# A sorted mixture of experts on one core: rows that carry their token's number, results scattered to token order, gate logits in wide matmuls

## The chip, the cores and the metric

The program runs on one core of a Trainium2 chip. The engines that matter are TensorE (PE: matrix products), VectorE (DVE: elementwise work and reductions), ScalarE (ACT: activations), GpSimd (POOL: here mostly the indirect DMAs) and SyncE (SP: plain DMAs). Each engine works through its own instructions in order and waits on semaphores. The metric is device time in microseconds, as the median of several runs; lower is better.

## What is computed

A decoder layer on 16 x 256 tokens of 256 channels in float32: a gated delta-rule attention, a cross attention, and a feed-forward block, each followed by a layer norm. The change is in the feed-forward block, a mixture of eight experts, of which each token uses two, and a shared expert that every token uses:

```python
logits = xt @ gate_w.T                        # 4096 tokens, 8 experts
scores = softmax(logits)
_, indices = top_k(scores + gate_bias, 2)
weights = take_along_axis(scores, indices, 1)
y = sum over the two chosen e: weights[e] * ((silu(xt @ w1[e].T) * (xt @ w3[e].T)) @ w2[e].T)
z = (silu(xt @ sw1.T) * (xt @ sw3.T)) @ sw2.T
x = layernorm(xt + y + z)
```

## The kernel before

Three stages follow each other: `delta_stage`, `cross_stage` and `moe_stage`. Between them a result goes through device memory.

The mixture sorts its work. All 4096 tokens give 8192 pairs of a token and an expert. Each pair gets a slot in a scratch tensor `xd` in device memory, so that the slots of one expert lie together and each expert starts at a multiple of 128. With the rounding up, NX = 71 tiles of 128 slots hold every case. `cross_stage` fills `xd` with zeros ahead of time with one DMA (L1215), so that slots that stay unused hold zeros; that DMA stands on SP's queue between the weights and the next batch's loads (L1202).

`moe_stage` then goes through four stretches.

Routing: SP loads the tokens, channels on the partitions, in eight groups of 512 (L1583), and the weights. For each group TensorE computes the gate logits (`score`, L1618): the tokens of a block of 128 are the stationary operand, the gate's eight columns the moving one, so that the logits come out with tokens on the partitions. Then it transposes the group into token order (`turn`, L1630), two halves of four transposes, which ScalarE copies into `xtok` (L1792). When all eight groups are through, VectorE computes the softmax and the two best experts (`route`). TensorE goes on with the shared expert for the first four groups (`shared`, `up`, `down`; L1652, L1657, L1672). After the third projection it computes each pair's rank in its expert (`ranks`, L1638), and VectorE turns the ranks into slots (`place`).

Scatter: GpSimd sends each block of 128 tokens twice, once to its first expert's slots and once to the second's (L2025), 64 indirect DMAs in all. VectorE multiplies the shared expert's halves (`hidden`, L1905) and adds its result to the tokens (`add`, L1912) meanwhile.

Experts: when all scatters have landed and the early shared part is added, SP loads the 71 tiles one after another into a ring of four buffers (L1597). For each tile TensorE transposes it (L1691), multiplies by the tile's expert's w1 and w3 (L1703, L1708), transposes the hidden tile (L1720) and multiplies by w2 (L1728). VectorE copies the result to a ring of three (`y_copy`, L1976), and SP stores it to the scratch tensor `yd` in the order of the slots (L1605).

End: TensorE computes the shared expert for the other four groups. GpSimd gathers, for each block of 128 tokens, its two result rows from `yd` by slot (L2032), through a ring of three pairs of buffers, which come free as VectorE has added them. `finish` on VectorE adds both rows times their weights (L1924) and takes the statistics (L1928, L1932) of a group; `norm` on ScalarE gives the reciprocal deviation with two table loads around it (L1774 to L1779); `shifts` and `scale` write the group's result, which SP stores (L1608). The order of these is written out: the first `finish` stands behind the fourth projection of this stretch, the next ones behind every second (FIRST_FIN).

Of the kernel before, what the change touches and what calls it, by code (L numbers as in the profile page):

```python
# [29 lines left out]
P = 128  # L30
# [31 lines left out]
XB, YB, GB = 4, 3, 3  # L62
N_EARLY = 4
FIRST_FIN = 3

# [1044 lines left out]
def cross_stage(nc, hold, dr, x1_dram, x2_dram, xd, used):  # L1110

    with ExitStack() as ctx:
# [11 lines left out]
        zeros = sb("zeros", [P, D])  # L1124
# [71 lines left out]
        def _(sp):  # L1196
# [12 lines left out]
            def first():  # L1209
                sp.sem_inc(S["x2_stored"], 16)  # L1210
                load(0, 0)
                for t, n in ((wq, "xwqT"), (wk, "xwkT"), (wv, "xwvT"), (wo, "xwoT")):
                    sp.dma_start(t[:, :, :], dr[n]).then_inc(weights, 16)
                sp.wait_ge(zeros_set, 1)
                sp.dma_start(xd.rearrange("(n p) d -> p n d", p=P), zeros[:, :].unsqueeze(1).to_broadcast([P, NX, D])  # L1215
                             ).then_inc(zeroed, 16)
# [193 lines left out]
        def _(dve):  # L1410
# [62 lines left out]
            def first():  # L1473
                dve.memset(mean_w[:, :], 1.0 / D)
                dve.memset(eps_t[:, :], EPS).then_inc(consts, 1)
                dve.memset(zeros[:, :], 0.0).then_inc(zeros_set, 1)
                for n in range(8):
                    qk_copy(0, 0, n)
# [4 lines left out]
        def _(pool):  # L1483
            pool.memset(ident[:, :], 0.0).then_inc(made, 1)
# [7 lines left out]
def moe_stage(nc, hold, dr, x2_dram, xd, yd, out):  # L1492

    with ExitStack() as ctx:
# [3 lines left out]
        def psum(name, shape):  # L1498
# [19 lines left out]
        xtok = sb("xtok", [P, NS, D])  # L1518
# [31 lines left out]
        xgt = [xtok[:, XB + i, :].rearrange("p (k t) -> p k t", k=KT) for i in range(2)]  # L1550
        yx = [xtok[:, XB + 2 + i, :] for i in range(YB)]
# [3 lines left out]
        yo = xtok[:, 0:SUB, :]  # L1555

        names = ("g_full", "g_sub", "g_exp", "g", "masks", "ranks_full", "slots", "of_tiles", "t_full", "t_copied", "a_full", "b_full",
                 "silu", "hid_ready", "o_full", "o_added", "xt_full", "xt_copied", "xa_full", "xb_full", "xsilu",
                 "h_ready", "ht_full", "ht_copied", "y_full", "y_copied", "scattered", "added", "stats", "aggr",
# [19 lines left out]
        def _(sp):  # L1579
# [12 lines left out]
            def load(i):  # L1592
# [3 lines left out]
                wait(sp, "xt_full", i - XB + 1)  # L1596
                sp.dma_start(xg[i % XB], xd[i * P:(i + 1) * P, :]).then_inc(xg_loaded[i % XB], 16)  # L1597
# [167 lines left out]
        def _(act):  # L1765
# [24 lines left out]
            for n in range(2 * NG):  # L1790
                wait(act, "t_full", n + 1)
                act.activation(xtok[:, 2 * n:2 * n + 2, :], (ps_t, ps_o[1])[n % 2][:, :, :], ACT.Copy  # L1792
                               ).then_inc(S["t_copied"], 1)
            wait(act, "g_sub", 1)
            act.activation(g_e[:, :, :], g_e[:, :, :], ACT.Exp).then_inc(S["g_exp"], 1)
# [30 lines left out]
        def _(dve):  # L1826
# [81 lines left out]
            def add(k, half):  # L1908
                for s in (2 * half, 2 * half + 1):
                    wait(dve, "o_full", 2 * k + half + 1)  # L1910
                    wait(dve, "t_copied", 2 * NG)
                    dve.tensor_tensor(acc[k][:, s, :], xtok[:, k * SUB + s, :], ps_o[half][:, s % 2, :],  # L1912
                                      ALU.add).then_inc(S["o_added"], 1)

            def finish(g):

                wait(dve, "o_added", SUB * (g + 1))
                for s in range(SUB):
                    j = g * SUB + s
                    dve.wait_ge(gathered[j % GB], 32 * (j // GB + 1))  # L1920
                    for n in range(2):
                        if n:
                            wait(dve, "added", 2 * j + 1)
                        dve.scalar_tensor_tensor(acc[g][:, s, :], got[j % GB][n], wts[n][:, j:j + 1], acc[g][:, s, :],  # L1924
# [21 lines left out]
            dve.wait_ge(consts, 4)  # L1946
            dve.wait_ge(small, 32)
            route()
            for k in range(N_EARLY + 1):
                for it in range(IT):  # L1950
                    if k < N_EARLY:
                        hidden(k, it)
                        if (k, it) == (0, 2):
# [52 lines left out]
        def _(pool):  # L2006
# [8 lines left out]
            pool.wait_ge(made, 5)  # L2015
# [19 lines left out]


def decoder_layer(nc, dr, x1_dram, x2_dram, out):

    with ExitStack() as hold:
        xd = nc.dram_tensor("xd_scratch", (NX * P, D), F32).ap()  # L2040
        yd = nc.dram_tensor("yd_scratch", (NX * P, D), F32).ap()
# [60 lines left out]
```

## Time and profile before

| | us |
|---|---|
| median of three runs | 4543.1 |
| lowest, highest | 4530.3, 4544.34 |
| profiled execution | 4544.22 |
| its span, first to last instruction | 4542.5 |
| TensorE busy | 3966.6 (87%) |
| VectorE busy | 2703.9 (60%) |
| ScalarE busy | 1735.3 (38%) |
| GpSimd busy | 415.6 (9%) |

The feed-forward block takes the span from about 3842 us on. Busy shares are averages over all stages; what ends each stretch is read from that stretch. Granted clock means the share of full speed that TensorE was given: 1.0 is its 2.4 GHz level and 0.5 the 1.2 GHz one. Float32 matmuls appear as two passes each: a group x4 of one line is two matmuls.

### The profile page before, as it was taken

The page shows a single profiled execution, that of the slowest core. Times are in us where ns is not written, and L with a number is a line of the kernel's source. Part 1 is how long each engine was busy: PE and PEld are TensorE (multiplying, and loading weights), DVE is VectorE, ACT ScalarE, POOL GpSimd, SP SyncE. Part 2 cuts the span into 40 slices and gives each one's busy share as a digit, 9 for nine tenths or more (in the row PEclk, how much of TensorE's full clock was granted, in tenths as well). Part 3 has the DMA queues.
Part 4 walks back from the last instruction along what each step waited for, and adds up shares of the span by engine and source line. Part 5 has one row for each costly group of instructions (what it writes and reads, how often), then busy time and mean ns, then how long its engine had stood idle before and what let it go on. Part 6 is the DMA issues. An engine that isn't in the chain of part 4 may idle for free. (4 is left out here: it accounts for less than half of the span.)

```text
span 4542.5 us, 121318 instructions
## 1 busy us (share of the span) xinstructions
PE 3966.6 (87%) x50142; PEld 3044.9 (67%) x50142; DVE 2703.9 (60%) x6183; ACT 1735.3 (38%) x4067; POOL 415.6 (9%) x793
## 2 busy tenths in 40 slices
PE   5888888888888888888888887699999998989996
PEld 4677777777767777767777776566666666656653
DVE  4777767766776776777677676344444443212224
ACT  3433433443343343344334332255555554112224
POOL 0010001001001100100100110000000000400004
PEclk9999899999999989999999998899999999899998
DMA  1000000000000000000000000300000001411113
GB/s 64 5 9 2 9 9 2 9 9 3 9 2 9 9 2 9 9 2 9 9 2 9 7 2 7 136 20 18 18 18 16 18 18 65 165 53 45 47 45 103
DMA packets 71468, 113.93 MB, mean 25 GB/s; under 512 B 7552, under 2 KB 59392, under 8 KB 68992
## 3 DMA queue, kind: packets, MB, share of 16 engines
q1 hardware_dynamic: 64896, 90.39, 5.8%
q0 software_dynamic: 6144, 16.79, 1.2%
q8 instruction: 396, 6.49, 0.6%
q14 instruction: 32, 0.26, 0.0%
HBM read 67.57 MB, written 39.58 MB: 24 GB/s over the span
## 5 line engine op out<-in xcount | busy, mean ns | idle before, releaser
L1081 POOL COPY XB<-gram 32x128 f32<-32x128 f32 (+1 forms) x640 | 287.3, 449 | 2492.6 <-DVE gram L870 2337.2
L905 DVE TENSOR_TENSOR XB<-XB,tmp 128x31 f32<-128x31 f32 (+15 forms) x992 | 340.6, 343 | 34.0
L1360 ACT ACTIVATE x_sc<-x_sc,x_mx 128x256 f32<-128x256 f32 x512 | 253.7, 497 | 277.9 <-DVE x_mx L1428 277.9
L902 DVE TENSOR_TENSOR tmp<-NB,XB 128x31 f32<-128x31 f32 (+15 forms) x992 | 339.4, 342 | 30.8
L1428 DVE CUSTOM_DVE_ANT_0 x_sc<-x_ps_s,x_am 128x256 f32<-128x256 f32 x512 | 186.5, 421 | 266.5 <-PE x_ps_s L1273 266.4
L302 PE MATMUL pj<-big,kc 64*64 64x192 f32 x2048 | 209.8, 337 | 80.0 <-DVE gram L870 68.3
L407 PE MATMUL ps_out<-gram,u_sb 64*64 64x64 f32 x2048 | 253.8, 225 | 0.0
L408 PE MATMUL ps_out<-gram,w_sb 64*64 64x64 f32 x2048 | 253.6, 224 | 0.0
L405 PE MATMUL ps_out<-big,st 64*64 64x64 f32 x1536 | 231.8, 248 | 22.1 <-ACT w_sb L702 21.6
L406 PE MATMUL ps_out<-big,st 64*64 64x64 f32 x1536 | 220.6, 225 | 0.0
L302 PEld LDWEIGHTS pj<-big,kc 64*64 64x64 f32 x2048 | 147.7, 139 | 107.3 <-issue 95.6
L870 DVE TENSOR_TENSOR gram<-pj,mask 128x384 f32<-128x384 f32 x256 | 138.2, 555 | 132.3 <-PE pj L302 125.8
L1976 DVE COPY f_xtok<-f_ps_o 128x256 f32<-128x256 f32 x71 | 30.2, 425 | 313.3 <-PE f_ps_o L1728 313.3
L694 ACT ACTIVATE big<-ps_out 128x256 f32<-128x256 f32 x128 | 49.5, 387 | 412.2 <-PE ps_out L408 412.2
L407 PEld LDWEIGHTS ps_out<-gram,u_sb 64*64 64x64 f32 x2048 | 187.5, 140 | 0.0
L408 PEld LDWEIGHTS ps_out<-gram,w_sb 64*64 64x64 f32 x2048 | 187.0, 140 | 0.0
L245 PE MATMUL pj<-xn,w_a 128*128 128x256 f32 x512 | 165.7, 480 | 20.3 <-DVE xn L810 20.3
L620 ACT ACTIVATE sp<-pj,a_bias 128x256 f32<-128x256 f32 x256 | 107.5, 471 | 191.1 <-PE pj L245 191.1
L672 ACT ACTIVATE v<-ps_out 128x256 f32<-128x256 f32 x128 | 48.6, 379 | 343.2 <-PE ps_out L324 343.2
L324 PE MATMUL ps_out<-w_v,xv 128*64 128x256 f32 x1024 | 158.1, 432 | 20.5 <-ACT big L694 17.5
L875 DVE TENSOR_TENSOR gram<-pj,mask 128x512 f32<-128x512 f32 x128 | 88.5, 692 | 142.3 <-PE pj L308 142.3
L338 PE MATMUL pj<-NB,gram 32*32 32x32 f32 x4096 | 87.0, 207 | 98.0 <-DVE NB L909 98.0
(255 smaller groups left out, 9708.3 us busy)
## 6 DMA issues: line engine op xcount, KB each, us to landing
xd_scratch<-x_zeros SPq DMA_DIRECT2D x1, 9088.0 KB, 39.1
f_xtok<-xd_scratch SPq DMA_DIRECT2D x71, 128.0 KB, 2.1
yd_scratch<-f_xtok SPq DMA_DIRECT2D x71, 128.0 KB, 1.7
xin<-in_xT SPq DMA_DIRECT2D x16, 256.0 KB, 4.4
y<-in_xT SPq DMA_DIRECT2D x16, 256.0 KB, 3.0
x_scratch<-x SPq DMA_DIRECT2D x16, 256.0 KB, 3.0
x_x<-x_scratch SPq DMA_DIRECT2D x16, 256.0 KB, 3.1
x_cx<-in_ctxT SPq DMA_DIRECT2D x16, 256.0 KB, 3.1
```

Source lines behind the costliest of these rows:

```text
L245: mm = pe.matmul(to[:, jj * T:(jj + 1) * T], w[:, k, J * P:(J + 1) * P], xn[:, k, :], start=k == 0, stop=k == KT - 1)
L302: mm = pe.matmul(bk[r:r + C, jj * W3:(jj + 1) * W3].rearrange("p (m t) -> p m t", m=3), kc[r:r + C, 0, j, c, 1:SEG], big[h][r:r + C, KR_S: ...
L324: mm = pe.matmul(ps_out[par * C:(par + 1) * C, 1, :, :].rearrange("p j t -> p (j t)"), xv[:, k, c * C:(c + 1) * C], wv[:, k, (h * 2 + par) ...
L405: pe.matmul(o, st[r:r + C, old, 0, j, :], big[h][r:r + C, QR_S, j, c, 1:SEG], start=True, stop=False)
L406: pe.matmul(o, st[r:r + C, old, 1, j, :], big[h][r:r + C, QR_R, j, c, 1:SEG], start=False, stop=False)
L407: pe.matmul(o, u_sb[r:r + C, j, :], G[h][r:r + C, 0, c, j, 2 * C:W3], start=c == 0, stop=False)
L408: mm = pe.matmul(o, w_sb[r:r + C, j, :], G[h][r:r + C, 1, c, j, C:2 * C], start=False, stop=True)
L902: dve.tensor_tensor(t, NB[:, s + 1:HALF, s:s + 1].to_broadcast([P, n, m]), XB[:, s:s + 1, 0:m].to_broadcast([P, n, m]), ALU.mult).then_inc ...
L905: dve.tensor_tensor(XB[:, s + 1:HALF, 0:m], XB[:, s + 1:HALF, 0:m], t, ALU.subtract).then_inc(inv, 1)
L1081: pool.tensor_copy(dv[rows, s, cs, :, :], G[h][rows, s, cs, :, half * HALF:half * HALF + HALF]).then_inc(S["diag"], 1)
L1360: act.activation(sc[:, h % SB, qt, :], sc[:, h % SB, qt, :], ACT.Exp, scale=-1.0, bias=mx[:, h % SB, qt:qt + 1], accum_out=sums[:, h % SB, ...
L1428: dve.tensor_tensor_reduce(sc[:, slot, qt, :], ps_s[par][:, qt, :], am[i][:, qt, :], -1.0, 3.0e38, ALU.add, ALU.min, mx[:, slot, qt:qt + 1 ...
```

## The change

Rows carry their token's number. `xd` and `xtok` get a 257th column. GpSimd makes a list of token numbers (`token`), VectorE writes it into that column, and the scatter sends rows of 257 numbers, so 1028 bytes instead of 1024. All 32 scatters for the first expert go first. Then VectorE adds 4096 to the numbers (at RENUMBER_AT, in front of the eleventh product of the early shared expert), and the 32 scatters for the second follow. The zero fill gives unused slots numbers from 8192 on.

Results go to token order. After it has copied tile i out of its transposes, VectorE also copies the number column as indices (`place_of`). GpSimd scatters the tile's result to the rows of `yd` that these name (one at a time, each waits for the one before to land). SP does not store y any more. Unused slots write to 128 rows behind the others.

Plain loads for gathers. At the end SP loads, for 256 tokens at a time, two tiles of 256 KB from `yd` (`fetch`), in a ring of three, and GpSimd has nothing to do.

Wide gate logits. The gate's eight columns become the stationary operand and 512 tokens the moving one, two matmuls per group. VectorE copies the logits (8 partitions, 512 tokens) to SBUF. `by_token` brings them into the old layout with 32 small matmuls against the identity. All scores stand ahead of `by_token`, and it ahead of all transposes. The ranks move to behind the first projection (RANKS_AT). The exponent on ScalarE stands between the second and the third copy.

```diff
-        zeros = sb("zeros", [P, D])
+        zeros = sb("zeros", [P, D + 1])
...
+            pool.iota(zeros[:, D:D + 1], pattern=[[0, 1]], base=2 * B * T, channel_multiplier=1,
+                      allow_small_or_imprecise_dtypes=True).then_inc(zeros_set, 1)
...
-        got = [[xtok[:, XB + 2 + YB + 2 * i + n, :] for n in range(2)] for i in range(GB)]
+        got = [[xtok[:, XB + 4 * i + 2 * n:XB + 4 * i + 2 * n + 2, 0:D] for n in range(2)] for i in range(GB)]
...
+        lg = [hid[g // IT][0:E, g % IT, :] for g in range(NG)]
...
                 wait(sp, "xt_full", i - XB + 1)
+                wait(sp, "placed", i - XB + 1)
                 sp.dma_start(xg[i % XB], xd[i * P:(i + 1) * P, :]).then_inc(xg_loaded[i % XB], 16)
...
-            for i in range(NX):
-                if i + XB < NX:
-                    load(i + XB)
-                wait(sp, "y_copied", i + 1)
-                sp.dma_start(yd[i * P:(i + 1) * P, :], yx[i % YB]).then_inc(yx_stored[i % YB], 16)
+            for i in range(XB, NX):
+                load(i)
+
+            def fetch(u):
+
+                wait(sp, "added", 4 * (u - GB + 1))
+                for n in range(2):
+                    first = n * B * T + u * 2 * P
+                    sp.dma_start(got[u % GB][n], yd[first:first + 2 * P, :].rearrange("(s p) d -> p s d", p=P)
+                                 ).then_inc(gathered[u % GB], 16)
+
+            for i in range(YB):
+                sp.wait_ge(yx_stored[i], 16 * len(range(i, NX, YB)))
+            for g in range(GB):
+                fetch(g)
             for g in range(NG):
+                for u in range(2 * g + GB, min(2 * g + GB + 2, 2 * NG)):
+                    fetch(u)
                 wait(sp, "y_ready", SUB * (g + 1))
                 sp.dma_start(out[:, g * SUB:(g + 1) * SUB, :], yo).then_inc(S["stored"], 16)
...
-                for s in range(SUB):
-                    for kt in range(KT):
-                        mm = pe.matmul(ps_g[:, 0, :, g * SUB + s], xt[:, g, kt, s * P:(s + 1) * P], gate[:, kt, :],
-                                       start=kt == 0, stop=kt == KT - 1)
-                if g == NG - 1:
-                    mm.then_inc(S["g_full"], 1)
+                wait(pe, "l_copied", g - 3)
+                for kt in range(KT):
+                    mm = pe.matmul((ps_a + ps_b)[g % 4][0:E, :], gate[:, kt, :], xt[:, g, kt, :], start=kt == 0,
+                                   stop=kt == KT - 1)
+                mm.then_inc(S["l_full"], 1)
+
+            def by_token():
+
+                for g in range(NG):
+                    wait(pe, "l_copied", g + 1)
+                    for s in range(SUB):
+                        mm = pe.matmul(ps_g[:, 0, :, g * SUB + s], lg[g][:, s * P:(s + 1) * P], ident[0:E, 0:E],
+                                       start=True, stop=True)
+                mm.then_inc(S["g_full"], 1)
...
             for g in range(NG):
                 score(g)
+            by_token()
+            for g in range(NG):
                 for half in range(2):
                     turn(g, half)
-            shared(range(N_EARLY), lambda k, it: ranks() if (k, it) == (0, 2) else None)
+            shared(range(N_EARLY), lambda k, it: ranks() if (k, it) == (0, RANKS_AT) else None)
...
-            wait(act, "g_sub", 1)
-            act.activation(g_e[:, :, :], g_e[:, :, :], ACT.Exp).then_inc(S["g_exp"], 1)
+                if n == 1:
+                    wait(act, "g_sub", 1)
+                    act.activation(g_e[:, :, :], g_e[:, :, :], ACT.Exp).then_inc(S["g_exp"], 1)
...
+            dve.tensor_copy(xtok[:, :, D], token[:, :]).then_inc(S["numbered"], 1)
             dve.wait_ge(small, 32)
+            for g in range(NG):
+                wait(dve, "l_full", g + 1)
+                dve.tensor_copy(lg[g], (ps_a + ps_b)[g % 4][0:E, :]).then_inc(S["l_copied"], 1)
             route()
             for k in range(N_EARLY + 1):
                 for it in range(IT):
+                    if (k, it) == RENUMBER_AT:
+                        wait(dve, "scattered", 16 * NS)
+                        dve.tensor_scalar(xtok[:, :, D], token[:, :], float(B * T), None, ALU.add
+                                          ).then_inc(S["numbered"], 1)
...
                 dve.tensor_copy(xgt[i % 2].rearrange("p k t -> p (k t)"), ps_t[:, 0, :]).then_inc(S["xt_copied"], 1)
+                dve.tensor_copy(place_of[:, i:i + 1], xg[i % XB][:, D:D + 1]).then_inc(S["placed"], 1)
...
-            for j in range(NS):
-                for n in range(2):
+            for n in range(2):
+                wait(pool, "numbered", n + 1)
+                for j in range(NS):
                     pool.indirect_dma_start(xd[:, :], bass.IndirectOffsetOnAxis(ap=slot[n][:, j:j + 1], axis=0),
                                             xtok[:, j, :], None).then_inc(S["scattered"], 16)
-            for i in range(YB):
-                pool.wait_ge(yx_stored[i], 16 * len(range(i, NX, YB)))
-            for j in range(NS):
-                wait(pool, "added", 2 * (j - GB + 1))
-                for n in range(2):
-                    pool.indirect_dma_start(got[j % GB][n], None, yd[:, :],
-                                            bass.IndirectOffsetOnAxis(ap=slot[n][:, j:j + 1], axis=0)
-                                            ).then_inc(gathered[j % GB], 16)
+            for i in range(NX):
+                wait(pool, "placed", i + 1)
+                wait(pool, "y_copied", i + 1)
+                if i:
+                    pool.wait_ge(yx_stored[(i - 1) % YB], 16 * ((i - 1) // YB + 1))
+                pool.indirect_dma_start(yd[:, :], bass.IndirectOffsetOnAxis(ap=place_of[:, i:i + 1], axis=0),
+                                        yx[i % YB], None).then_inc(yx_stored[i % YB], 16)
```

## Rows read from the trace of the kernel before

**Rows 1.** Busy us by engine in stretches, then granted clock, DMA share, GB/s.

```profile
core 0: us, PE busy (x) PEld busy (x) DVE busy (x) ACT busy (x) POOL busy (x), PEclk, DMA share, GB/s
3877.00:3887.00 10.00, 10.00 (x49) 10.00 (x49) 0.85 (x2) 2.36 (x5) 0.00 (x0) 0.50 1.00 424
3887.00:3891.00 4.00, 4.00 (x9) 1.93 (x8) 2.23 (x5) 2.63 (x4) 0.00 (x0) 0.50 0.46 197
3891.00:3895.00 4.00, 4.00 (x10) 1.73 (x9) 3.73 (x9) 0.74 (x2) 0.00 (x0) 0.93 0.00 0
```

**Rows 2.** Chain that ended last, routing: start us, us, engine, tile, line, instructions.

```profile
3882.65 3.21 PE f_ps_g L1618 x16
...
3887.67 3.41 PE f_ps_a L1652 x4
3891.08 2.03 PE f_ps_b L1657 x4
```

**Rows 3.** Timeline, routing: start, us, engine, line, operation [idle before, what ended it].

```profile
3852.20 0.93 PEld L1618 LDWEIGHTS f_ps_g<-f_gate,f_xt 128*128 128x128 f32 x4 [0.33 <-DMA f_xt<-x_scratch]
...
3886.00 0.42 DVE L1855 TENSOR_REDUCE f_g_m<-f_ps_g 128x32 f32<-128x256 f32 x1 [43.56 <-PE f_ps_g L1618]
...
3887.70 0.60 ACT L1792 ACTIVATE f_xtok<-f_ps_o 128x512 f32<-128x512 f32 x1 [0.26 <-PE f_ps_o L1630]
...
3896.30 0.42 DVE L1867 TENSOR_TENSOR f_g_c<-f_sel 128x256 f32<-128x256 f32 x1
...
3900.87 0.69 DVE L1873 TENSOR_TENSOR_SCAN f_cum<-f_keep,f_ps_g 128x256 f32<-128x256 f32 x1
...
3907.24 1.39 POOL L2025 DMA_INDIRECT xd_scratch<-f_xtok,f_slot  x1 [64.05 <-DVE f_slot L1887]
```

**Rows 4.** Timeline, scatter stretch, of VectorE, TensorE and GpSimd.

```profile
3939.44 0.75 DVE L1912 TENSOR_TENSOR f_xt<-f_xtok,f_ps_o 128x256 f32<-128x256 f32 x2 [2.70 <-PE f_ps_o L1672]
...
3966.75 10.52 PE L1672 MATMUL f_ps_o<-f_w,f_hid 128*128 128x256 f32 x48
...
3987.45 0.96 POOL L2025 DMA_INDIRECT xd_scratch<-f_xtok,f_slot  x1 [0.30 <-issue]
```

**Rows 5.** DMA issues, count, KB, median us to landing; gathers' ns min/median/max.

```profile
f_xt<-x_scratch SPq DMA_DIRECT2D x8, 512.0 KB, 9.0
...
xd_scratch<-f_xtok,f_slot POOLq DMA_INDIRECT x64, 2.4
...
L2032 POOL DMA_INDIRECT f_xtok<-yd_scratch,f_slot x64: 940/946/1137, 4413.8 to 4529.5; - x64
```

**Rows 6.** Chain that ended last, two of the 71 expert tiles.

```profile
4246.03 1.73 PE f_ps_o L1728 x8
...
4247.98 1.72 PE f_ps_a L1703 x4
...
4251.85 1.73 PE f_ps_o L1728 x8
```

**Rows 7.** Timeline, end stretch, of VectorE and TensorE.

```profile
4425.28 2.83 DVE L1924 SCALAR_TENSOR_TENSOR f_xt<-f_xtok,f_wts,f_xt 128x256 f32<-128x256 f32 x6
...
4445.86 1.00 DVE L1924 SCALAR_TENSOR_TENSOR f_xt<-f_xtok,f_wts,f_xt 128x256 f32<-128x256 f32 x2 [2.60 <-DMA f_xtok<-yd_scratch,f_slot]
...
4516.05 8.92 PE L1672 MATMUL f_ps_o<-f_w,f_hid 128*128 128x256 f32 x32 [8.70 <-DVE f_hid L1905]
...
4516.69 2.84 DVE L1924 SCALAR_TENSOR_TENSOR f_xt<-f_xtok,f_wts,f_xt 128x256 f32<-128x256 f32 x6
...
4535.09 0.36 DVE L1932 BATCH_NORM_AGGREGATE f_mv<-f_stats 128x2 f32<-128x6 f32 x4
```

**Rows 8.** Groups by line: busy us, mean ns | idle before: another narrow matmul.

```profile
L270 PE MATMUL pj<-w_bg,xn 128*64 128x8 f32 x1024 | 35.4, 204 | 0.0
```

**Rows 9.** Zero fill of the scratch tensor, and the next batch's first projection.

```profile
L1215 SPq DMA_DIRECT2D xd_scratch<-x_zeros x1: 1522/1522/1522, 2882.7 to 2882.7; - x1
...
DMA to landing us min/median/max: 39.1/39.1/39.1
...
2933.86 3.72 PE L1256 MATMUL x_ps_p<-x_x,x_w_q 128*128 128x256 f32 x16
```

More of the change, by code:

```diff
@@ L64 @@
 FIRST_FIN = 3
+RANKS_AT = 0
+RENUMBER_AT = 2, 2
 def delta_stage(nc, hold, dr, x1_dram):
@@ L1213, in first @@
                     sp.dma_start(t[:, :, :], dr[n]).then_inc(weights, 16)
-                sp.wait_ge(zeros_set, 1)
-                sp.dma_start(xd.rearrange("(n p) d -> p n d", p=P), zeros[:, :].unsqueeze(1).to_broadcast([P, NX, D])
+                sp.wait_ge(zeros_set, 2)
+                sp.dma_start(xd.rearrange("(n p) d -> p n d", p=P), zeros[:, :].unsqueeze(1).to_broadcast([P, NX, D + 1])
                              ).then_inc(zeroed, 16)
@@ L1475, in first @@
                 dve.memset(eps_t[:, :], EPS).then_inc(consts, 1)
-                dve.memset(zeros[:, :], 0.0).then_inc(zeros_set, 1)
+                dve.memset(zeros[:, 0:D], 0.0).then_inc(zeros_set, 1)
                 for n in range(8):
@@ L1516, in moe_stage @@
         xt = sb("xt", [P, NG, KT, TT])
-        xtok = sb("xtok", [P, NS, D])
+        xtok = sb("xtok", [P, NS, D + 1])
+        token = sb("token", [P, NS])
+        place_of = sb("place_of", [P, NX], U32)
         sil = sb("sil", [P, 2, TT])
@@ L1549, in moe_stage @@
         xg = [xtok[:, i, :] for i in range(XB)]
-        xgt = [xtok[:, XB + i, :].rearrange("p (k t) -> p k t", k=KT) for i in range(2)]
-        yx = [xtok[:, XB + 2 + i, :] for i in range(YB)]
-        got = [[xtok[:, XB + 2 + YB + 2 * i + n, :] for n in range(2)] for i in range(GB)]
+        xgt = [xtok[:, XB + i, 0:D].rearrange("p (k t) -> p k t", k=KT) for i in range(2)]
+        yx = [xtok[:, XB + 2 + i, 0:D] for i in range(YB)]
+        got = [[xtok[:, XB + 4 * i + 2 * n:XB + 4 * i + 2 * n + 2, 0:D] for n in range(2)] for i in range(GB)]
         h = [hid[0][:, i, :] for i in range(2)]
         ht = [hid[0][:, 2 + i, :].rearrange("p (i t) -> p i t", i=IT) for i in range(2)]
-        yo = xtok[:, 0:SUB, :]
-        names = ("g_full", "g_sub", "g_exp", "g", "masks", "ranks_full", "slots", "of_tiles", "t_full", "t_copied", "a_full", "b_full",
+        yo = xtok[:, 0:SUB, 0:D]
+        lg = [hid[g // IT][0:E, g % IT, :] for g in range(NG)]
+        names = ("l_full", "l_copied", "g_full", "g_sub", "g_exp", "g", "masks", "ranks_full", "slots", "of_tiles", "t_full", "t_copied", "a_full", "b_full",
                  "silu", "hid_ready", "o_full", "o_added", "xt_full", "xt_copied", "xa_full", "xb_full", "xsilu",
-                 "h_ready", "ht_full", "ht_copied", "y_full", "y_copied", "scattered", "added", "stats", "aggr",
+                 "h_ready", "ht_full", "ht_copied", "y_full", "y_copied", "scattered", "numbered", "placed", "added", "stats", "aggr",
                  "rs_ln", "rs_ready", "shifted", "y_ready", "stored")
@@ L1911, in add @@
                     wait(dve, "t_copied", 2 * NG)
-                    dve.tensor_tensor(acc[k][:, s, :], xtok[:, k * SUB + s, :], ps_o[half][:, s % 2, :],
+                    dve.tensor_tensor(acc[k][:, s, :], xtok[:, k * SUB + s, 0:D], ps_o[half][:, s % 2, :],
                                       ALU.add).then_inc(S["o_added"], 1)
@@ L1919, in finish @@
                     j = g * SUB + s
-                    dve.wait_ge(gathered[j % GB], 32 * (j // GB + 1))
+                    dve.wait_ge(gathered[j // 2 % GB], 32 * (j // 2 // GB + 1))
                     for n in range(2):
@@ L1923, in finish @@
                             wait(dve, "added", 2 * j + 1)
-                        dve.scalar_tensor_tensor(acc[g][:, s, :], got[j % GB][n], wts[n][:, j:j + 1], acc[g][:, s, :],
+                        dve.scalar_tensor_tensor(acc[g][:, s, :], got[j // 2 % GB][n][:, s % 2, :], wts[n][:, j:j + 1], acc[g][:, s, :],
                                                  ALU.mult, ALU.add).then_inc(S["added"], 1)
@@ L1950, in _ @@
                 for it in range(IT):
+                    if (k, it) == RENUMBER_AT:
+                        wait(dve, "scattered", 16 * NS)
+                        dve.tensor_scalar(xtok[:, :, D], token[:, :], float(B * T), None, ALU.add
+                                          ).then_inc(S["numbered"], 1)
                     if k < N_EARLY:
                         hidden(k, it)
-                        if (k, it) == (0, 2):
+                        if (k, it) == (0, RANKS_AT):
                             place()
@@ L2014, in _ @@
                       allow_small_or_imprecise_dtypes=True).then_inc(made, 1)
-            pool.wait_ge(made, 5)
+            pool.iota(token[:, :], pattern=[[P, NS]], base=0, channel_multiplier=1,
+                      allow_small_or_imprecise_dtypes=True).then_inc(made, 1)
+            pool.wait_ge(made, 6)
             pool.affine_select(out=ident[:, :], in_=ident[:, :], compare_op=ALU.not_equal, fill=1.0, base=0,
```

6 lines of the change are left out of this document (3 added, 3 removed).

## Prediction, made before the changed kernel was run

> **What bounds the kernel now.** I read the slices of the page first: up to about 3840 us the two attention stages run, and of their code the change touches only the zero fill. Then I read stage by stage from 3842 us, with the chain of waits beside the timeline of each engine.
>
> Routing (3847 to 3907 us): TensorE is busy without a gap and yet at a granted clock of 0.50, the 1.2 GHz level, until the 512-column matmuls of the shared expert have run for a while; then it is 0.93 [rows 1]. One group of 512 tokens takes 3.21 us of gate scores and two transposes up to 5.02 us, eight groups in a row, and only behind the last does VectorE start to route [rows 2, 3]. From the shared expert's start (3887.67) to the first scatter (3907.24) pass 19.6 us, as the ranks stand behind the third projection.
>
> Scatter: GpSimd issues 64 scatters, (3987.45 - 3907.24)/63 = 1.27 us each, while TensorE ended the early shared expert at 3966.75 + 10.52 = 3977.3 [rows 4]. The last issue plus 2.4 us of landing [rows 5] is 3989.9, where the first expert tile is fetched. So the scatters end this stage, with 12.6 us of slack on TensorE.
>
> Expert tiles: one per 5.82 us on TensorE [rows 6], whose passes fill all of it; the stores of y lie beside it.
>
> End: each of eight groups is finished by VectorE from 8 gathered buffers. Six of the eight sums run, then VectorE stands 2.60 us for a gather (2.56 to 2.72 in seven groups), and a group comes every (4516.69 - 4425.28)/6 = 15.2 us [rows 7]. TensorE needs less per group at its high clock: two projections of eight passes of 512 columns, 3.44 us each by the pass of [rows 6], and sixteen of 256 down, 3.44 too: 10.3 us. The pace is a loop: sums, statistics, the norm on ScalarE with its table load, two silus, two products on VectorE, next sums.
>
> **The change part by part, against the profiled execution: 4542.5 us of span, 1.7 us around it.**
>
> Gate scores. Per group two matmuls, four passes of 512 columns, replace sixteen passes of 8 columns. Four such passes take 3.41 us at the 0.50 clock [rows 2] and 1.72 at the high one [rows 6]. So at the low clock this is 0.2 us worse than 3.21, at the high one 1.5 better. The second group's data is there at 3852.2 [rows 3]; the later loads land a median 9.0 us after issue [rows 5], and seven of them, sent by 3850, come faster than they are used. I take the first two groups as slow (the second from 3852.2 for 3.41) and six at the high level, because 512-column passes are what raised it from 0.50 to 0.93 [rows 1]: 3865.9. All slow would be 3876.1.
>
> The turn to token order (by_token) adds 32 matmuls, 64 passes of 8 columns, each with 128 columns of weights from 8 partitions. Upper end: the score pass of before, 3.21/16 = 0.20 us, sum 12.8. Lower end: the nearest narrow pass, 64 columns of weights at 35.4/1024 = 0.035 us [rows 8], sum 2.2. I take 9.6, between 12.8 and its half at the high clock, because the shape is that of the score pass.
> The Trainium skill ("TensorE: Matmul & The Clock Gate", LDWEIGHTS) says that a weight load goes by its columns and that the rows don't matter; by it the 8 partitions save nothing, which is the upper part of that range. No row shows an 8-row load; by the lower end instead the sum below would be 7.4 us less.
>
> Transposes: unchanged, 16 halves of (5.02 - 3.21)/2 = 0.90 us, 14.4 (the copies of ScalarE, 0.60 each [rows 3], would hold them to 9.6 at best). They now run while VectorE routes. The eight copies of logits on VectorE lie beside the scores. ScalarE's exponent, moved between copies, holds the transposes for under 1 us. So the shared expert starts at 3865.9 + 9.6 + 14.4 = 3889.9: **+2.2 us**.
>
> Ranks after the first projection. Routing took 3886.00 to 3896.7 [rows 3], 10.7; from 3875.5 it ends at 3886.5, ahead of the ranks. After the shared expert's start: first projection pair at the low clock 5.4 (3.41 + 2.03 [rows 2]), ranks 0.9, VectorE to the second slot 6.1 (3900.87 to about 3906.9) and 0.3: first scatter at +12.7 instead of +19.6: **-6.9 us**.
>
> The scatters in two halves: the second waits until VectorE has written new numbers, which waits until 32 have landed: 2.4 us [rows 5] plus about 0.8 of VectorE and hops, less the pitch of 1.27: **+1.9 us** (0.6 to 3). Behind the waiting VectorE stand the product of the tenth projection and all after it, and behind these TensorE. VectorE gets there 51.8 us after the shared expert's start (3939.44 [rows 4]); the 32nd lands at 12.7 + 31 x 1.27 + 2.4 = 54.5, and that product's matmul ends at about 55: nothing lost, and 12 us of slack on TensorE if it is. Rows of 1028 instead of 1024 bytes: no such scatter in the trace; GpSimd's gathers lie at 0.94 to 1.14 us [rows 5] against its scatters' 0.96 [rows 4], so -1 to +12 us for 64, and I take 0, the median's side.
>
> Experts: x loads stand alone on SP's queue, four tiles, 23 us, ahead. VectorE gets one 128x1 copy more per tile, behind the copy of an x tile that is needed two tiles later. The scatter of y moves to GpSimd, issue and landing 2.4 us, one at a time, inside 5.82: **0**. The store left SP, whose queue no longer holds the x loads.
>
> Zero fill: issued at 2882.7, landed after 39.1 us, at 2921.8; the next batch's load is queued behind it and is used at 2933.86 [rows 9]. 12 us cover it; beyond 30% longer it costs what goes past. **0**.
>
> End: plain loads of 256 KB, two per half group, three halves ahead, each asked for a whole group before its use. The first loads can go at about 4414, 11 us ahead of 4425.28. The wait of 2.63 leaves six periods: **-15.8**, so 12.6 us remain, over TensorE's 10.3; late next is the loop over ScalarE itself. Last group: the seventh's sums start at 4500.9 instead of 4516.69. TensorE's last down pass took 8.92 us at a low clock after an idle of 8.7 [rows 7]; at the high level 6.9 (32 passes of 256 columns), from 0.6 ahead of these sums: the second half's adds end at +7.2, then shift 0.2, sums and statistics 5.2: statistics end at +12.6. From there the rows of before have 4542.5 - 4535.4 = 7.1 us. +19.7 instead of 25.8: **-6.1**.
>
> Sum: +2.2 - 6.9 + 1.9 - 15.8 - 6.1 = -24.7. Span 4517.8, time 4519.5. The profiled execution (4544.2) lies 1.1 us over the median of 4543.1, and the three runs spread over 14 us.
>
> **The rivals.**
> *The wide scores don't raise the clock* (4532.9). Eight of 128 columns of the array do work. For it: TensorE was busy throughout 3877 to 3887 and still at 0.50 [rows 1]. Against it: long passes raised it within the next stretch. Then scores end at 3876.1, by_token takes 12.8, and the shared expert starts at 3903.3: +15.6 - 6.9 + 1.9 = +10.6, with -21.9 at the end.
> The Trainium skill (same page, Part 1, What's actually happening) says that the low clock is the default and that a busy engine releases it; taken plainly the old scores would have run at 2.4 GHz, and the trace disagrees (0.50 with 10.00 of 10.00 us busy). So I don't lean on it for the new ones.
>
> *All of routing at the high clock* (4511.5). Scores 3865.9, by_token 6.4, transposes at ScalarE's 9.6: 3881.9, -5.8 instead of +2.2. Against it: transposes between scores ran at 0.50.
>
> *The end does not shorten* (4541.4). The loads could come late behind the output stores on the same queue, or the chain hold the group at 15.2 anyway. Then only -2.8 stays. For it: SP waits for a group's result before its store. Against: the next group's loads stand ahead of that wait in SP's order.
>
> *Slower: GpSimd sets the tile* (about 4568). Scatter i waits for tile i's copy and for scatter i-1 to land. If one takes longer than a tile, 71 tiles pay. It decides from 5.82 + 24.7/71 = 6.17 us per scatter; at 6.5 it costs 48 us. Against it: landing 2.4 us with issues every 1.27.
>
> **How the numbers follow.** Forecast 4519.5: 0.58. Low clock 4532.9: 0.18. All high 4511.5: 0.10. End not shortened 4541.4: 0.07. GpSimd 4568: 0.07. A measurement of this kernel tells about 0.3% (13.6 us) from no change, so faster means below 4529.5. Faster: the forecast less a little for slower scatters (0.56), the all-high case, and 0.08 of the low-clock case with cheaper turns: 0.74. Within 0.3%: the rest of low clock and end: 0.18. Slower: 0.08. The range goes from the all-high case less the cheap turn (2.2 instead of 6.4), 4507, to 4537, the low clock with some dearer scatters.
>
> **What would show it.** Gate scores of about 1.7 us per group from the third on, at a clock over 0.9; by_token between 6 and 13 us; the first scatter 12 to 13 us after the shared expert's start; one gap of about 3 us in the middle of the scatters; tiles still 5.82 us apart, without a wait of VectorE for a y store; no wait of the sums for loads, groups 12.6 us apart, with ScalarE's norm between. Wrong would be scores of 3.4 us, groups that keep 15 us, or tiles over 6 us.

## The result and the profile after

The changed kernel takes 4515.3 us (median of 17 runs, 4498.8 to 4529.0) against 4540.75 us (17 runs, 4529.3 to 4551.9): a ratio of 0.9947 with a 95% interval of 0.9935 to 0.9958, some 24 us less. The forecast was 4519.5 us.

The profiled execution of the changed kernel has a span of 4508.7 us, 33.8 less than the one before. Not all of that is the change. The first attention stage, whose code is untouched, ended 9.4 us earlier in it (the cross stage's first load is issued at 2869.5 instead of 2878.9), and over the twelve executions profiled here that point lies anywhere between 2869.5 and 2888.1. So below each stage is measured from its own start, in the run's own timeline:

| us | before | after | difference | predicted |
|---|---|---|---|---|
| cross stage (first x load to gate load) | 962.8 | 965.8 | +3.0 | 0 |
| routing (gate load to first scatter) | 65.5 | 55.5 | -10.0 | -4.7 |
| scatters (first issue to first tile's load) | 82.7 | 85.5 | +2.8 | +1.9 |
| expert tiles (to the last copy of y) | 420.9 | 421.2 | +0.3 | 0 |
| end (from there to the end of the span) | 131.6 | 111.1 | -20.5 | -21.9 |

The sum of the last column is -24.7, that of the measured one -24.4.

**Routing** [rows 1 to 3]. The timeline of TensorE (start, us, line, operation, passes) has the first two groups' scores, those of the next two in one row, then the turn to token order, some of the sixteen half transposes, the first matmul of the shared expert's first projection pair and the ranks behind that pair:

```profile
3840.54 3.57 PE L1639 MATMUL f_ps_a<-f_xt,f_gate 128*8 128x512 f32 x4 [9.79 <-DMA f_xt<-x_scratch]
3845.83 1.88 PE L1639 MATMUL f_ps_a<-f_xt,f_gate 128*8 128x512 f32 x4 [1.71 <-DMA f_xt<-x_scratch]
3847.55 3.60 PE L1639 MATMUL f_ps_b<-f_xt,f_gate 128*8 128x512 f32 x8
...
3857.94 10.53 PE L1648 MATMUL f_ps_g<-f_ident,f_hid 8*128 8x8 f32 x64
3868.40 1.11 PE L1659 MATMUL f_ps_t<-f_ident,f_xt 128*128 128x128 f32 x4
...
3878.80 0.66 PE L1659 MATMUL f_ps_t<-f_ident,f_xt 128*128 128x128 f32 x4
...
3880.00 1.88 PE L1681 MATMUL f_ps_a<-f_xt,f_w 128*128 128x512 f32 x4
...
3883.44 0.59 PE L1667 MATMUL f_ps_g<-f_g_c,f_before 128*128 128x256 f32 x2
```

The first group takes 3.57 us, from the second on a group takes half of that. by_token is 10.5 us for 64 passes. The half transposes come every 0.93 us at first and every 0.68 later. The same stretch in windows of 4 us (busy us of TensorE, its weight loads, VectorE, ScalarE, GpSimd; then the granted clock, DMA share, GB/s) shows why:

```profile
3839.34:3843.34 4.00, 2.80 (x4) 0.39 (x4) 0.00 (x0) 0.00 (x0) 0.00 (x0) 0.50 1.02 397
3843.34:3847.34 4.00, 2.29 (x5) 0.36 (x5) 0.68 (x1) 0.00 (x0) 0.00 (x0) 0.85 1.01 371
3847.34:3851.34 4.00, 4.00 (x10) 0.81 (x9) 1.51 (x3) 0.00 (x0) 0.00 (x0) 1.00 1.05 393
...
3859.34:3863.34 4.00, 4.00 (x30) 4.00 (x30) 0.00 (x0) 0.00 (x0) 0.00 (x0) 0.78 1.03 438
3863.34:3867.34 4.00, 4.00 (x21) 4.00 (x20) 0.00 (x0) 0.00 (x0) 0.00 (x0) 0.50 1.00 426
...
3871.34:3875.34 4.00, 3.89 (x25) 2.59 (x23) 3.76 (x8) 3.51 (x6) 0.00 (x0) 0.94 1.03 438
```

The clock goes up to 1.00 (2.4 GHz) with the wide scores, comes down to 0.50 (1.2 GHz) inside by_token though TensorE is busy 4.00 of 4.00 us there, and returns during the transposes. From then on ScalarE's copies, 3.5 of 4 us busy, pace the transposes.

**Scatters** [rows 4]. The timeline of GpSimd and VectorE, where the numbers are rewritten:

```profile
3929.41 0.96 POOL L2069 DMA_INDIRECT xd_scratch<-f_xtok,f_slot  x1 [0.30 <-issue]
3930.68 0.96 POOL L2069 DMA_INDIRECT xd_scratch<-f_xtok,f_slot  x1 [0.31 <-issue]
3933.87 0.20 DVE L1989 TENSOR_SCALAR f_xtok<-f_token 128x32 f32<-128x32 f32 x1 [3.18 <-DMA xd_scratch<-f_xtok,f_slot]
3934.34 0.96 POOL L2069 DMA_INDIRECT xd_scratch<-f_xtok,f_slot  x1 [2.70 <-DVE f_xtok L1989]
```

One pitch of 3.66 us between 1.27 us ones: +2.4. The scatter itself is 0.96 us with its 1028-byte rows as before.

**Zero fill** [rows 9]. The page's list of DMA issues (count, KB, us to landing) and the next batch's first projection:

```profile
xd_scratch<-x_zeros SPq DMA_DIRECT2D x1, 9123.5 KB, 51.6
...
2925.88 3.69 PE L1258 MATMUL x_ps_p<-x_x,x_w_q 128*128 128x256 f32 x16 [1.59 <-DMA x_x<-x_scratch]
```

39.1 us have become 51.6, and TensorE waits 1.59 us for the x that is queued behind.

**Tiles.** The scatters of y, from the view of their line (count, ns min/median/max):

```profile
L2076 POOL DMA_INDIRECT yd_scratch<-f_xtok,f_place_of x71: 959/962/971, 3997.1 to 4399.3; - x71
```

71 of them in 402.2 us, one per 5.75 us: they keep the tiles' pace.

**End** [rows 7]. The timeline of VectorE, a whole period and what follows the last:

```profile
4474.54 3.75 DVE L1956 SCALAR_TENSOR_TENSOR f_xt<-f_xtok,f_wts,f_xt 128x256 f32<-128x256 f32 x8
4478.21 1.40 DVE L1960 BATCH_NORM_STATS2 f_stats<-f_xt 128x6 f32<-128x256 f32 x4
4479.52 0.36 DVE L1964 BATCH_NORM_AGGREGATE f_mv<-f_stats 128x2 f32<-128x6 f32 x4
4482.39 0.69 DVE L1937 TENSOR_TENSOR f_hid<-f_sil,f_ps_b 128x512 f32<-128x512 f32 x1 [2.51 <-ACT f_sil L1801]
...
4487.16 3.75 DVE L1956 SCALAR_TENSOR_TENSOR f_xt<-f_xtok,f_wts,f_xt 128x256 f32<-128x256 f32 x8
...
4495.26 0.75 DVE L1944 TENSOR_TENSOR f_xt<-f_xtok,f_ps_o 128x256 f32<-128x256 f32 x2 [2.11 <-PE f_ps_o L1701]
...
4501.03 0.36 DVE L1964 BATCH_NORM_AGGREGATE f_mv<-f_stats 128x2 f32<-128x6 f32 x4
```

All eight sums run in one go; no wait for a load is left. From the first group's sums (4412.03) to the seventh's are 75.1 us, 12.5 a period instead of 15.2. What VectorE waits for now is a silu, 2.51 us. ScalarE, same period:

```profile
4479.92 0.30 ACT L1807 ACTIVATE f_rs<-f_mv,f_eps_t 128x4 f32<-128x4 f32 x1 [5.37 <-DVE f_mv L1964]
4480.24 0.21 ACT L1809 ACTIVATE f_rs<-f_rs 128x4 f32<-128x4 f32 x1
4480.47 1.28 ACT L1810 ACT_TABLE_LOAD   x1
4481.76 0.60 ACT L1801 ACTIVATE f_sil<-f_ps_a 128x512 f32<-128x512 f32 x1
```

That silu stands behind a norm which waited 5.37 us for the sums. TensorE in turn waits for the product before its last down pass:

```profile
4486.52 8.70 PE L1701 MATMUL f_ps_o<-f_w,f_hid 128*128 128x256 f32 x32 [6.02 <-DVE f_hid L1937]
```

### The profile page after: what moved, and what is told of

Read it like the earlier page. It is cut to its first block and busy times, and to the rows that moved or that the text cites. A ratio compares the mean times of both kernels' runs of the same rounds, so it can differ in the third digit from the quotient of the medians.

```text
span 4508.7 us, 121447 instructions
## 1 busy us (share of the span) xinstructions
PE 3948.3 (88%) x50110; PEld 3015.0 (67%) x50110; DVE 2712.5 (60%) x6264; ACT 1735.2 (38%) x4067; POOL 423.1 (9%) x802
## 5 line engine op out<-in xcount | busy, mean ns | idle before, releaser
L326 PE MATMUL ps_out<-w_v,xv 128*64 128x256 f32 x1024 | 155.2, 426 | 20.5 <-ACT big L696 17.5
L407 PEld LDWEIGHTS ps_out<-big,st 64*64 64x64 f32 x1536 | 150.9, 137 | 24.9 <-issue 24.9
## 6 DMA issues: line engine op xcount, KB each, us to landing
xd_scratch<-x_zeros SPq DMA_DIRECT2D x1, 9123.5 KB, 51.6
```

The lines of the kernel that those rows point to most:

```text
L326: mm = pe.matmul(ps_out[par * C:(par + 1) * C, 1, :, :].rearrange("p j t -> p (j t)"), xv[:, k, c * C:(c + 1) * C], wv[:, k, (h * 2 + par) ...
L407: pe.matmul(o, st[r:r + C, old, 0, j, :], big[h][r:r + C, QR_S, j, c, 1:SEG], start=True, stop=False)
```

## The experiments

Ratios are to the kernel before, timed beside each of them; each row of stages is one execution. What each stage took, read as in the table above:

| us | cross | routing | scatters | end | ratio, 95% interval |
|---|---|---|---|---|---|
| after | 965.8 | 55.5 | 85.5 | 111.1 | 0.9947 [0.9935, 0.9958] |
| e1_routing_only | 963.1 | 58.2 | 82.6 | 131.7 | 0.9977 [0.9965, 0.9989] |
| e2_order_only | 962.8 | 65.7 | 84.9 | 111.2 | 0.9965 [0.9952, 0.9977] |
| e3_ranks_late | 962.4 | 62.5 | 85.1 | 111.1 | 0.9956 [0.9941, 0.9971] |
| e4_fill_late | 959.3 | 58.3 | 85.1 | 112.3 | 0.9945 [0.9931, 0.9959] |
| e8_renumber_halves | 962.9 | 58.2 | 82.9 | 111.2 | 0.9922 [0.9908, 0.9937] |
| e9_norm_later | 962.4 | 55.6 | 85.0 | 96.0 | 0.9899 [0.9883, 0.9916] |
| e10_all | 962.1 | 55.3 | 83.0 | 96.0 | 0.9904 [0.9888, 0.9921] |

An interval is some 6 us to either side, so a step of 2 or 3 us is judged by its stage, not by the ratio. The tiles took 420.5 to 421.6 us in all of them.

**The two halves of the change, apart.** First the routing alone, on the kernel before: the wide scores with the copies of the logits, by_token and the exponent after the second copy, and this order:

```diff
-            for g in range(NG):
-                score(g)
+            for g in range(NG):
+                score(g)
+            by_token()
+            for g in range(NG):
                 for half in range(2):
                     turn(g, half)
-            shared(range(N_EARLY), lambda k, it: ranks() if (k, it) == (0, 2) else None)
+            shared(range(N_EARLY), lambda k, it: ranks() if (k, it) == (0, 0) else None)
```

> The kernel before with the wide gate logits, their turn to token order, the exponential after the second copy and the ranks after the first projection pair; no number column, no sorted scatters, the gathers as before. Theory (the parts of the change add up, and this part gave the 10.0 us that the routing stretch lost): from the stage's start to the first scatter 55.5 us instead of 65.5, the zero fill lands in 39 us and costs nothing, the stretch from the last expert tile to the end stays at 131.7 us; the time falls by 10 us, a ratio of 0.9978. Rival (only the earlier ranks gain, the wide scores give back what they save): about 59 us to the first scatter, a fall of 6.9 us, a ratio of 0.9985.

The end kept its 131.7 us and the fill its 39.1, and the time fell by 0.23%. Routing took 58.2 us, between the two expectations; that the ratio came out as the first one's is within the noise of the times. Its TensorE timeline tells where 2.6 us went:

```profile
3847.64 3.57 PE L1620 MATMUL f_ps_a<-f_xt,f_gate 128*8 128x512 f32 x4 [9.86 <-DMA f_xt<-x_scratch]
3853.03 3.58 PE L1620 MATMUL f_ps_a<-f_xt,f_gate 128*8 128x512 f32 x4 [1.81 <-DMA f_xt<-x_scratch]
3856.40 4.79 PE L1620 MATMUL f_ps_b<-f_xt,f_gate 128*8 128x512 f32 x8
...
3867.99 9.78 PE L1629 MATMUL f_ps_g<-f_ident,f_hid 8*128 8x8 f32 x64
```

Here the second group and half of the third ran at the low clock too. This seems a matter of the execution and not of this kernel, as far as one execution of each can tell: of the runs whose scores are the changed kernel's, e8_renumber_halves has such rows too, e3_ranks_late, e9_norm_later and e10_all have those of after, and e4_fill_late lies between (3.23 us for its second group), with 58.3 us of routing.

Then the rest alone, on the changed kernel: the old scores between the transposes, the exponent last, `RANKS_AT = 2`.

> The changed kernel with the old narrow scores between the transposes, the exponential last and the ranks after the third projection pair; the number column, the sorted scatters and the plain loads stay. Theory: the end stretch keeps its 111.1 us (20.5 less than before), the scatters keep their longer 85.5 us (2.8 more), the cross stage its 3.0 more, and the routing goes back to 65.5 us from the stage's start to the first scatter; the time falls by 14 to 15 us against before, a ratio of 0.9968. Rival (the end is shorter because the routing came earlier, or the parts overlap): the end stretch above 115 us, or a time within 0.1% of the changed kernel's.

65.7 us of routing, 111.2 of end: the theory's numbers. The cross stage, expected 3.0 us longer, kept 962.8; of that below. By the stages the two halves don't touch each other.

**Scores or ranks?** On the changed kernel:

```diff
-RANKS_AT = 0
+RANKS_AT = 2
```

> The changed kernel with the ranks and slots after the third projection pair again instead of the first. Theory: the first scatter comes 10.7 + 2 x 3.44 = 17.6 us after the shared expert's start instead of 10.7, so some 62.4 us after the stage's start, and everything behind it moves by the same 6.9 us: the time is 6.9 us above the changed kernel's, a ratio to before near 0.9962. Rival (the first tile is set by the early shared expert and not by the scatters once they start this early): less than 3 us is lost, a ratio of 0.995 to 0.9955.

The first scatter came 62.5 us after the stage's start, 7.0 later than in after, and the scatter stretch did not shrink in return. So the ranks' place is worth 7.0 us, and the wide scores with by_token and the exponent's new place the other 3.0 of the 10 (62.5 against 65.5), or 0.4 in an execution like e1's, whose routing is 2.6 us longer than that of after.

**The zero fill.** Moved from the end of the first loads to behind the second batch's, on the changed kernel:

```diff
                 if more:
                     load(b + 1, 1 - i)
+                if before is None:
+                    zero_fill()
```

> The changed kernel with the zero fill issued behind the second batch's three loads instead of ahead of them; nothing else. Theory (the fill in rows of 1028 bytes lands in 51.6 us instead of 39.1 and holds up the second batch's load of x, for which TensorE then stood idle 1.59 us): the load of x lands in under 10 us, TensorE's idle time before the first projection of the second batch goes, the cross stage falls from 965.8 to about 963 us, the time by 2 to 3 us against the changed kernel, a ratio to before near 0.9941. Rival (the 3.0 us of the cross stage are a difference between executions, and the idle time only took slack): the idle time goes and the cross stage stays within 1 us of 965.8.

The idle time went and this execution's cross stage was 6.6 us shorter. But e2, e3, e8 and e9, with the long fill in its old place, have 962.4 to 962.9 us, the same as before's 962.8, and no idle time for that load; their fills landed after 49.3 to 50.3 us. So the +3.0 of after is not the fill's regular cost: the fill ends about where its cover does, and in one of five executions, the one with the longest fill, it showed, with 1.59 us; the other 1.4 us no run repeated. The theory had the right cause and took one execution's size for the rule. A late fill has another gain, with either row length: 958.9 to 959.5 us in e4 to e7, but 962.1 in e10_all below; the times don't resolve it, and why one of five lacks it is open.

What the row length itself does was asked on the kernel before with its fill at the late place, where little else is in flight, in one execution each: rows of 1024, 1028 and 1280 bytes (`flat[0:cut].rearrange("(n p d) -> p n d", p=P, d=257)` and `d=320`).

> The kernel before with its zero fill (rows of 1024 bytes) issued behind the second batch's loads, as e4_fill_late did for rows of 1028 bytes, which then landed in 38.1 us against 49.8 to 51.6 us beside the first loads. Theory (the row's length makes the difference): 39.1 x 38.1 / 50.5, about 29 us to landing. Rival (row length costs only beside other transfers): about 38 us, as with 1028 bytes. Either way the cross stage falls from 962.8 to about 959.5 us, if what e4_fill_late gained was the first loads' company.

> The same, the same 9088 KB written as one flat stretch in rows of 1028 bytes (and one short transfer for the rest): the tensor keeps its 1024-byte rows, only the pieces change. Theory (the length of a piece decides): about 38 us to landing. Rival (it is the tensor's row pitch or its address): about 29 us, as e5_fill_1024_late.

> The same in rows of 1280 bytes, a multiple of 256 bytes. Theory (a piece that is not a multiple of 64 or more bytes costs extra): 29 us or less. Rival (any piece above 1024 bytes costs extra): about 38 us or more.

The list of DMA issues (count, KB, us to landing), 1024 bytes:

```profile
xd_scratch<-x_zeros SPq DMA_DIRECT2D x1, 9088.0 KB, 29.0
```

1028 bytes:

```profile
xd_scratch<-x_zeros SPq DMA_DIRECT2D x1, 8995.0 KB, 36.5
```

1280 bytes:

```profile
xd_scratch<-x_zeros SPq DMA_DIRECT2D x1, 8960.0 KB, 27.3
```

Per byte, 1028 takes (36.5/8995)/(29.0/9088) = 1.27 times as long as 1024, and 1280 takes 0.95. It is neither length above 1024 nor the tensor's pitch: what the 1028-byte rows have alone is a length that is no multiple of a larger unit (8 to 256 bytes would fit), and with it starts that shift from row to row. Windows of 10 us inside the fills (the last three columns are granted clock, DMA share and GB/s) show DMA busy throughout and moving less, 1024 bytes first:

```profile
2932.00:2942.00 10.00, 10.00 (x60) 7.15 (x62) 6.14 (x26) 5.40 (x19) 0.00 (x0) 0.92 1.05 352
```

and 1028 bytes:

```profile
2942.00:2952.00 10.00, 10.00 (x65) 7.24 (x65) 5.89 (x23) 4.52 (x15) 0.00 (x0) 1.00 1.09 287
```

The Trainium skill ("DMA: Bandwidth & Descriptors", How a descriptor splits into AXI transactions) has an aligned descriptor split into pieces of 256 bytes and a rest, and has the first piece of one that starts off a 256-byte boundary begin at the boundary below. By that a row of 1028 bytes is five pieces and one of 1024 is four. An estimate by that count is 1.25 times the time per row, and the measured 1.27 lies near it; for 1280, five full pieces, it is 1.0 per byte against 0.95 measured. An estimate by the 32-byte beats of the same section is about 1.14 for 1028, further off. No trace shows the pieces themselves: that they are the cause is argued, not shown, and neither the unit nor a row's length apart from its start was varied further.

**The gap between the halves of the scatters.** The numbers rewritten in two pieces of 16 columns, each with a semaphore of its own:

```diff
-RENUMBER_AT = 2, 2
+RENUMBER_AT = (2, 0), (3, 0)
...
-                    if (k, it) == RENUMBER_AT:
-                        wait(dve, "scattered", 16 * NS)
+                    if (k, it) in RENUMBER_AT:
+                        half = RENUMBER_AT.index((k, it))
+                        js = slice(half * NS // 2, (half + 1) * NS // 2)
+                        wait(dve, f"scattered{half}", 16 * NS // 2)
...
```

> The changed kernel with the number column rewritten in two halves, the first when the first 16 scatters have landed. Theory (the longer scatter stretch, 85.1 to 85.5 us instead of 82.7, is GpSimd's wait for the rewrite, 3.66 us of pitch at that place instead of 1.27): all 64 scatters keep 1.27 us, the stretch falls by 2.4 us to about 83.0 us, the time by as much, a ratio to before near 0.9942. Rival (GpSimd stops for VectorE in any case, or the longer rows lengthen the rest): the stretch stays above 84.5 us.

The stretch is 82.9 us, as before the change. GpSimd goes on at 1.27 us beside the rewriting (timeline of GpSimd and VectorE):

```profile
3932.50 0.96 POOL L2072 DMA_INDIRECT xd_scratch<-f_xtok,f_slot  x1 [0.30 <-issue]
3933.13 0.31 DVE L1991 TENSOR_SCALAR f_xtok<-f_token 128x16 f32<-128x16 f32 x1
3933.76 0.96 POOL L2072 DMA_INDIRECT xd_scratch<-f_xtok,f_slot  x1 [0.30 <-issue]
```

So the gap was the wait for the rewrite alone, and longer rows cost the scatters nothing. Its ratio lies lower than the 2.4 us explain (0.9922 where 0.9942 was expected, which lies just outside its interval); no stage shows more, and why is open.

**What sets the end's period now.** On the changed kernel the norm's functions move behind the next silu, the shifts and the scaling a step later:

```diff
                     g, late = divmod(n - FIRST_FIN, 2)
                     if late:
-                        scale(g)
-                    else:
                         norm(g)
+                    elif g:
+                        scale(g - 1)
...
-                        if late:
-                            shifts(g)
-                        else:
+                        if not late:
+                            if g:
+                                shifts(g - 1)
                             finish(g)
```

> The changed kernel with ScalarE's normalizing functions of a group placed behind the next silu instead of ahead of it, and the shifts and scaling one step later; nothing else. Theory (the end stretch's period of 12.5 us is no longer set by loads from memory but by a loop: VectorE's sums and statistics 5.5 us, then ScalarE's logarithm, exponential and 1.28 us table load ahead of the silu that TensorE's next step needs): the loop opens, the period falls to TensorE's own two projection pairs and half a down pass, 4 x 1.88 + 3.62 = 11.1 us or a little less, over six periods some 8 to 10 us, the end stretch from 111.1 to about 102 us, a ratio to before near 0.9925. Rival (the period is VectorE's or the plain loads' and the order does not matter): the end stretch within 2 us of 111.1.

The end fell to 96.0 us, 15.1 less, more than was expected. Timeline of ScalarE:

```profile
4442.66 2.08 ACT L1816 ACTIVATE f_xtok<-f_xt,f_shift,f_rs 128x256 f32<-128x256 f32 x4 [2.62 <-DVE f_shift L1969]
4444.64 0.58 ACT L1801 ACTIVATE f_sil<-f_ps_a 128x512 f32<-128x512 f32 x1
4445.24 1.28 ACT L1805 ACT_TABLE_LOAD   x1
4447.92 0.30 ACT L1807 ACTIVATE f_rs<-f_mv,f_eps_t 128x4 f32<-128x4 f32 x1 [1.40 <-DVE f_mv L1965]
```

and of TensorE at the stretch's end:

```profile
4467.39 1.88 PE L1686 MATMUL f_ps_b<-f_xt,f_w 128*128 128x512 f32 x4
4469.11 10.52 PE L1701 MATMUL f_ps_o<-f_w,f_hid 128*128 128x256 f32 x48
```

The silu now runs ahead of the norm. The sums come every 10.3 us (4411.52 to 4473.55 in six periods), which is TensorE's own 10.3 of the prediction's count; the expectation had used 11.1 from durations that overlap by an issue. The rest, some 2 us, goes with the last down pass: it follows without idle time, at a granted clock of 1.00, and the 48 passes of its row take 10.52 us, 0.22 each. The changed kernel's 32 took 8.70, 0.27 each, after 6.02 us of idle time: the granted clock was 0.50 up to 4489.5 and 1.00 from 4490.0 on.

All three at once:

> e4_fill_late, e8_renumber_halves and e9_norm_later in one kernel. Theory (they lie in different stages and add): cross stage 959.3 us, scatter stretch 82.9 us, end stretch as in e9_norm_later (about 102 us); 3 + 2.4 + 9 = 14 us below the changed kernel, a ratio to before near 0.9915. Rival (what one gives the next stage takes back): the stages as named, but a time within 5 us of the changed kernel's.

Scatters 83.0 and end 96.0 add as expected; the cross stage with 962.1 did not repeat the 959.3. Its ratio can't be told from e9_norm_later's. Both are faster than the changed kernel, by about 0.5% (their intervals end at 0.9916 and 0.9921, that one's begins at 0.9935), some 46 us under the kernel before.

## Why the prediction was right or wrong, step by step

The forecast of 4519.5 us is 4 us above the median, and its sum of -24.7 is near that of the stages, -24.4. That it came so near is luck in part: routing gave 5.3 us more than forecast, while the scatters, the end, the tiles and the cross stage gave 5.6 less (0.9, 1.4, 0.3 and 3.0), and the 3.0 belong to that one execution.

- **Gate scores.** The prediction had two groups slow and six fast, ending 24.2 us after the stage's start. Measured: 22.6 (one slow group), 24.1 (e4, nearly two) or 25.6 (two and a half, e1 and e8). The mechanism and the size hold; the rival with the low clock all through is out. (VectorE's routing after them would by the prediction's own terms have ended at 3875.5 + 10.7 = 3886.2, not 3886.5; nothing hung on it.)
- **by_token.** 9.6 us taken, 9.7 to 11.2 measured. In after that is 10.53/64 = 0.16 us a pass, near the 0.20 of the old scores though a load has 8 rows instead of 128, and far from the 0.035 of the low end; in the 4 us where the clock was 0.50, 21 passes were counted, 0.19 us each, beside the old scores' 0.20 at the same clock. The Trainium skill ("TensorE: Matmul & The Clock Gate", LDWEIGHTS) has the time of a load go by its columns and not by its rows, and these two figures agree. What the prediction did not see is that the clock comes down again within this step: its 9.6 lay between the prices at the two clocks without saying where each would hold.
- **Transposes.** The step that failed: 14.4 us taken, 11.6 measured (3868.40 to 3880.00). The clock rose before they were done, and then ScalarE's copies set the pace, the "best" that the prediction named and did not take. The shared expert started 1.3 us earlier against the stage's start, not 2.2 later (in e1 1.3 later, as two and a half of its groups were slow).
- **Ranks.** -6.9 taken for their place, 7.0 by e3. But the first projection pair was sized at the low clock, 5.4 us, and ran at 1.00 in 3.44, so the first scatter stands 10.9 us after the shared expert's start, not 12.7. Transposes and pair together are most of the 5.3 us that routing beat its forecast by.
- **Renumbering.** +1.9 taken, +2.4 measured, for the reason given (e8). TensorE lost nothing, as argued: its passes follow each other without idle time there, and it ended the early shared expert 8.6 us before the first tile was asked for. Rows of 1028 bytes in the scatters: 0 taken, 0 measured.
- **Experts.** 0 taken, +0.3 measured, inside the spread of 420.5 to 421.6.
- **Zero fill.** 0 taken, with a limit of 30% at which it would begin to cost. It got 32% longer in after, where 1.59 us showed, and 26 to 29% in the four others, where nothing did, which fits the limit. Taking a fill of 0.4% more bytes for unchanged was the gap in the reasoning, and that the cover of 12 us was just long enough is luck.
- **End.** Period 12.6 taken, 12.5 measured, over the loop that was named as late next. The last group: 6.9 us taken for the last down pass, 8.70 measured: TensorE stood idle 6.02 us ahead of it, and its first passes ran at the low clock, as [rows 7] had shown with 8.70 us of idle time and 8.92 of passes. The forecast had no reason for that idle time to go; the whole tail is 21.5 us instead of 19.7. That idle time belongs to the same loop, which e9 showed by opening it.
- **Rivals.** "All of routing at the high clock" is out by the windows in by_token and "the end does not shorten" by the 12.5 us. "GpSimd sets the tile" is out too: GpSimd waited for the tiles (336.7 us in all for their numbers), not the tiles for it.

## What to carry to other kernels

When a wait in a loop goes, look at once for the next one in the engines' program order: here a norm placed ahead of a silu that did not need it held three engines at 12.5 us where TensorE needs 10.3, and calls moved by one place gave 15 us, over half of what the whole change did. Adding one element to a row can change the cost of a large plain transfer by far more than its bytes, as in the fill, and what hides the transfer has to be checked; the tiles' loads of 128 such rows land in 2.1 us with either length. Rows of 1280 bytes would have cost nothing more per byte, but there are a quarter more bytes then: an estimate from e7 for the whole fill at the late place is 27.3 x 11360/8960 = 34.6 us, beside e4's 38.1. Compare profiled executions stage by stage, since the end of an untouched stage alone moved by up to 19 us between them.

## What the runs showed of the hardware

- TensorE's granted clock fell from 1.00 to 0.50 within by_token, while TensorE was busy without a gap and its weight loads with it, and rose again in the transposes behind it. In the wide scores it rose 9 to 10 us after the stage's start in four executions, 13 in one and 16 in two; in these three the first scatter came some 2.7 us later.
- A fill of about 9 MB with rows of 1028 bytes needed 1.27 times the time per byte of 1024-byte rows (one execution each); scatters of 128 rows through GpSimd don't notice (0.96 us each, 1.27 apart, with either).
- The idle gap ahead of the last down pass was paid twice: 6.02 us of waiting, and 0.27 us a pass instead of 0.22 behind it, as its first passes ran at a granted clock of 0.50.
